# A graph layer with experts on one core: a new step grid for the job stages, one-hot rows made one by one, own buffers for the last job

## The diff under test

Step offsets of all stages get names and new values. A job's stages stand mostly on half bodies, jobs start 16 instead of 17 steps apart at steps that are multiples of 4, a job spans 47 instead of 34 steps, and its result is added at offset 43 instead of 31. The result buffer gets a third copy; the mixing product goes to bank 5 instead of 4, and its last addition (`base`) becomes a stage of its own. In `weigh` the maximum with 1 is left out (a 49th slot holds 1e-20 instead), two copies of single columns are left out, and each half body's 8 one-hot rows are written by eight instructions of 64 columns that compare and multiply, in place of two instructions of 512 columns. The last job has its own buffers for the three inputs of its last product. Before, the stages of a job stood at these offsets: graph product 2, norm 4 to 8, turned 10, logits, shared layer and experts 12 and 13, gates 14, 17 and 20, second layers 16, weights turned 24 and spread 26, gated 27, output 30, result 31.

```diff
-    EVERY = 17
+    EVERY = 16
     SAME_AT = {EXP0 - 2 + (5 * k) // 3: k for k in range(1, HALO)}
+    AT_Y, AT_MOMENTS, AT_ZN, AT_ZT, AT_LOG, AT_EA, AT_EB, AT_L2 = 5, 7, 11, 14, 16, 17, 20, 24
+    AT_GA, AT_GB, AT_GC, AT_GT, AT_SPREAD, AT_GATED, AT_OUT, AT_RES, AT_STORE = 17, 20, 22, 27, 29, 31, 42, 43, 46
+    SPAN = AT_STORE + 1
+    AT_SCALE, AT_QT, AT_MIX = 6, 13, 23
+    LEAD = AT_MIX - 6
+    AT_LN, AT_BASE = LEAD + AT_MOMENTS, LEAD + 11
+    AT_X, AT_BST = LEAD - 1, LEAD + 15
+    assert LEAD == EVERY + 1
     def summed(b):
...
-    MLP_AT, at = [], P2_AT[-1] + 28
+    MLP_AT, at = [], P2_AT[-1] + 31
     for n in range(PAIRS):
         at = max(at, summed((needed(n) - 1) // 2) + 8)
+        at = -(-at // 4) * 4
         MLP_AT.append(at)
-        at += EVERY if n < PAIRS - 2 else 9
+        at += EVERY if n < PAIRS - 2 else 12
     LASTJOB = PAIRS - 1
-    VERDICT = MLP_AT[-2] + 16
-    P3_AT = [t_ - 13 for t_ in [MLP_AT[0] - EVERY] + MLP_AT[:-1]]
-    END = MLP_AT[-1] + 34
+    VERDICT = MLP_AT[-2] + 30
+    P3_AT = [t_ - LEAD for t_ in [MLP_AT[0] - EVERY] + MLP_AT[:-1]]
+    END = MLP_AT[-1] + SPAN + 1
...
-        res = piece(2, 2, D)
+        res = piece(3, 2, D)
...
+        h2t_l, e2t_l, g5t_l = (front[:, BT * ROW + a_:BT * ROW + b_] for a_, b_ in (
+            (0, U2), (U2, U2 * (1 + NE // 2)), (U2 * (1 + NE // 2), U2 * (2 + NE // 2))))
+        e2t_l = e2t_l.rearrange("p (q n) -> p q n", q=NE // 2)
...
+        def gated_rows(job):
+            return (h2t_l, e2t_l, g5t_l) if isinstance(job, int) and job == LASTJOB else (h2t, e2t, g5t)
...
-                for n, o in due(step, P3_AT, 22):
-                    if o == 11:
+                for n, o in due(step, P3_AT, AT_BST):
+                    if o == AT_X:
                         if n:
                             sp.wait_ge(q_base, n)
                         else:
                             sp.wait_ge(c_tr, PAIRS)
                         sp.dma_start(x_in[0:U], pair_rows(x, n)).then_inc(q_x, 16)
-                    if o == 22:
+                    if o == AT_BST:
                         sp.wait_ge(q_base, n + 1)
                         sp.dma_start(pair_rows(base_dram, n), base_o[0:U]).then_inc(q_st, 16)
-                for n, o in due(step + 4, MLP_AT, 36):
+                for n, o in due(step + 4, MLP_AT, SPAN + 3):
                     if o == 0:
                         sp.wait_ge(g_st, 16 * needed(n))
                         load_agg(n, n)
-                    if o == 1:
+                    if o == 7:
                         sp.wait_ge(q_st, 16 * (n + 1))
                         load_rows(n, n)
-                    if o == 36:
+                    if o == AT_STORE + 4:
                         store_out(n, n)
...
                 act.wait_ge(f_2, job + 1)
-                act.wait_ge(f_o, job)
-                act.activation(h2t, bank[banks(job)[4]][:, 0:U2], ACT.Relu, bias=sb2_s[:, 0:1]).then_inc(f_h2, 1)
+                own_h2t, own_e2t, _ = gated_rows(job)
+                if own_h2t is h2t:
+                    act.wait_ge(f_o, job)
+                act.activation(own_h2t, bank[banks(job)[4]][:, 0:U2], ACT.Relu, bias=sb2_s[:, 0:1]).then_inc(f_h2, 1)
                 for q in range(NE // 2):
-                    last = act.activation(e2t[:, q], bank[banks(job)[2]][:, q * U2:q * U2 + U2], ACT.Relu, bias=eb2_s[:, q:q + 1])
+                    last = act.activation(own_e2t[:, q], bank[banks(job)[2]][:, q * U2:q * U2 + U2], ACT.Relu, bias=eb2_s[:, q:q + 1])
                 last.then_inc(f_e2, 1)
...
-                act.wait_ge(f_o, job)
-                act.copy(g5t[0:NE + 1], bank[banks(job)[4]][0:NE + 1, U2:2 * U2]).then_inc(f_gtc, 1)
+                own_g5t = gated_rows(job)[2]
+                if own_g5t is g5t:
+                    act.wait_ge(f_o, job)
+                act.copy(own_g5t[0:NE + 1], bank[banks(job)[4]][0:NE + 1, U2:2 * U2]).then_inc(f_gtc, 1)
...
+                    do(V.memset(found[:, b], 0.0))
                 do(V.tensor_tensor(eq, rows[:, :, :, 0], mine.unsqueeze(2).to_broadcast([P, n_, SLOTS]), ALU.is_equal))
                 do(V.tensor_tensor(pr, eq, rows[:, :, :, 1], ALU.mult))
-                if last:
-                    do(V.memset(found[:, b], 0.0))
                 do(V.tensor_reduce(found[:, b:b + 2, c0:c1:by], match[:, :, 0:n_], AX.X, ALU.add))
-                do(V.tensor_scalar(ratio[:, 0:n_], found[:, b, c0:c1:by], 1.0, None, ALU.max))
-                do(V.reciprocal(ratio[:, 0:n_], ratio[:, 0:n_]))
+                do(V.reciprocal(ratio[:, 0:n_], found[:, b, c0:c1:by]))
                 do(V.tensor_tensor(ratio[:, 0:n_], found[:, b + 1, c0:c1:by], ratio[:, 0:n_], ALU.mult))
                 do(V.tensor_tensor(wall[:, b, 1 + c0:1 + c1:by], wfw[:, b, c0:c1:by], ratio[:, 0:n_], ALU.add))
-                if hf == 1:
-                    t.mark(V.tensor_copy(wall[:, b, BT + 1:BT + 2], wall[:, b, BT:BT + 1]))
-                    do(V.tensor_copy(wall[:, b + 1, 0:1], wall[:, b, BT - 1:BT]))
                 if k >= 4:
                     dve.wait_ge(g_mm, 4 * (k - 3))
-                h = hot[:, k % 4]
-                def rows_hot(to, sl, count):
-                    do(V.tensor_tensor(to, iota64.unsqueeze(1).to_broadcast([P, count, WINDOW]),
-                                       rel[:, b, sl].unsqueeze(2).to_broadcast([P, count, WINDOW]), ALU.is_equal))
-                    return V.tensor_tensor(to, to, wall[:, b, sl].unsqueeze(2).to_broadcast([P, count, WINDOW]), ALU.mult)
+                def row_hot(i, c):
+                    if c == 0:
+                        w = wall[:, b - 1, BT - 1:BT]
+                    elif c == BT + 1:
+                        w = wall[:, b, BT:BT + 1]
+                    else:
+                        w = wall[:, b, c:c + 1]
+                    return V.tensor_scalar(hot[:, k % 4, i], iota64, rel[:, b, c:c + 1], w, ALU.is_equal, ALU.mult)
+                wide = list(range(2, 2 * LT + 1, 2)) + [0] if last else list(range(STEPS * hf, STEPS * hf + STEPS))
+                for i, c in enumerate(wide):
+                    if b or c:
+                        ins = row_hot(i, c)
+                ins.then_inc(g_hot, 1)
                 if last:
-                    t.mark(rows_hot(h[:, 0:LT], slice(2, 2 * LT + 1, 2), LT))
-                    rows_hot(h[:, LT:LT + 1], slice(0, 1), 1).then_inc(g_hot, 1)
-                    dve.wait_ge(v_own, t.count)
-                else:
-                    rows_hot(h, slice(STEPS * hf, STEPS * hf + STEPS), STEPS).then_inc(g_hot, 1)
...
                     dve.wait_ge(f_y, job + 1)
                     dve.wait_ge(f_bl, 16 * (job + 1))
@@ -1116,18 +1147,22 @@
...
+                    t.mark(V.tensor_copy(rbase[0:U], rstd[0:U, 0:2]))
+            def base(n):
+                dve.wait_ge(q_ln, 2 * n + 2)
+                dve.wait_ge(q_x, 16 * (n + 1))
+                t.settle()
+                if n:
+                    dve.wait_ge(q_st, 16 * n)
+                for s in range(2):
+                    t.mark(V.scalar_tensor_tensor(base_o[0:U, s], o_n[0:U, s], rbase[0:U, s:s + 1], x_in[0:U, s],
+                                                  ALU.mult, ALU.add))
+                t.settle()
+                V.tensor_tensor(base_o[0:U], base_o[0:U], gnnb_b[0:U].unsqueeze(1).to_broadcast([U, 2, D]),
+                                ALU.add).then_inc(q_base, 1)
...
-                    if o == 4:
-                        moments(n + 1 if n + 1 < PAIRS else None, n, n % 2)
-                    mixture(n, o, n % 2, n > 0)
+                    if o == AT_BASE:
+                        base(n)
+                for n, o in due(step, MLP_AT, SPAN):
+                    if o == AT_MOMENTS:
+                        moments(n + 1 if n + 1 < PAIRS else None, n, n % 3)
+                    mixture(n, o, n % 3, n > 0)
...
+            t.mark(V.memset(match[:, 0, :, SLOTS:], 1e-20))
+            do(V.memset(match[:, 1, :, SLOTS:], 0.0))
...
                 if n == 0:
                     pe.wait_ge(k_cp, 2 * QUADS)
+                else:
+                    pe.wait_ge(q_trc, n)
...
                 else:
-                    pe.wait_ge(f_e2, earlier(17, P3_AT[n] + 14, 0))
+                    pe.wait_ge(q_ln, 2 * n)
+                    pe.wait_ge(f_ra, earlier(AT_EA, P3_AT[n] + AT_MIX, 0))
+                    pe.wait_ge(f_e2g, earlier(AT_SPREAD, P3_AT[n] + AT_MIX, 0))
...
-                        last = M(bank[4][0:U, s * D:s * D + D], q_t[:, k, s * U:s * U + U], mix_w[:, k], start=(k == 0),
+                        last = M(bank[5][0:U, s * D:s * D + D], q_t[:, k, s * U:s * U + U], mix_w[:, k], start=(k == 0),
...
-            def experts1(job, half, last):
+            def experts1(job, half, last, mixes):
                 if not last:
                     pe.wait_ge((f_e2g, f_gtc)[half], job)
+                    if half == 0:
+                        pe.wait_ge(q_ln, 2 * mixes)
                 elif half:
```

(102 more changed lines are left out.)

53 lines of the change are left out of this document (27 added, 26 removed).

## What the kernel has to compute

```python
# x (6250, 256); src, dst, edge_type (106250,), edges sorted by dst
xn = layernorm(x)
w = alpha[edge_type, 0]
support = xn @ weight
gnn = segment_sum(w[:, None] * support[dst], src, 6250)
gnn = gnn + segment_sum(w[:, None] * support[src], dst, 6250) + bias
q, k, v = heads(xn @ Wqkv)                 # 8 heads of 32
q = softmax(q, -1) * SCALE; k = softmax(k, nodes)
mix = layernorm_gamma((q @ (k^T v)) @ Wout)
x = x + gnn + mix
z = layernorm(x)
shared = relu(relu(z @ sW1 + sb1) @ sW2 + sb2) @ sW3 + sb3
all_out = experts(z, eW1, eb1, eW2, eb2, eW3, eb3)   # 4 experts, two hidden layers
top2 weights of softmax(z @ gW + gb), softmaxed again, weigh the experts
return x + shared + gated
```

## Baseline

| | |
|---|---|
| time, median of 3 | 1389.49 us |
| profiled execution | 1398.07 us, span 1396.4 us |
| TensorE busy | 1038.3 us (74%) |
| VectorE busy | 927.6 us (66%) |
| GpSimd busy | 899.1 us (64%) |
| ScalarE busy | 403.6 us (29%) |
| chain that ended last | PE 48%, DVE 36%, issue 5%, DMA 5%, ACT 4% |
| from 600 to 1200 us: GpSimd idle before a gather | 117.6 us put down to issue, 75.9 us to the sums on TensorE |
| granted TensorE clock, mean | 0.819 |

### Its profile

How to read it: one execution, slowest core, us unless ns; L and a number is a source line. 1 busy time by engine, 2 the same in 40 slices (tenths; PEclk the granted TensorE clock), 3 DMA queues, 4 the chain that set the end, 5 groups by cost and what they waited for, 6 DMA issues and landing times.

```text
span 1396.4 us, 17099 instructions
## 1 busy us (share of the span) xinstructions
PE 1038.3 (74%) x5052; PEld 692.2 (50%) x5052; DVE 927.6 (66%) x2824; ACT 403.6 (29%) x1543; POOL 899.1 (64%) x900
## 2 busy tenths in 40 slices
PE   5158878845788777986778977788667896778877
PEld 3143456623556444654445644465444564445554
DVE  7553786598775586675876658667587665767731
ACT  6462351212223222232221322223222132222321
POOL 4576777777777765677666676667766667666200
PEclk9569998966897878887888787888787878788867
DMA  7786566756666655555555565555555556555310
GB/s 172 195 244 169 161 186 198 210 169 172 173 177 184 172 158 146 159 169 168 148 165 158 157 172 153 151 157 171 168 145 167 158 156 178 150 147 159 86 32 16
DMA packets 128227, 222.53 MB, mean 159 GB/s; under 512 B 26058, under 2 KB 86371, under 8 KB 128132
## 3 DMA queue, kind: packets, MB, share of 16 engines
q0 software_dynamic: 54752, 152.23, 39.4%
q1 hardware_dynamic: 73236, 69.18, 17.3%
q10 hardware_dynamic: 144, 0.01, 0.0%
HBM read 188.52 MB, written 32.82 MB: 159 GB/s over the span
## 4 chain that ended last, share of the span: by engine, by line
PE 48%; DVE 36%; issue 5%; DMA 5%; ACT 4%; SPq 1%; DVEq 0%; ACTq 0%
PE bank L1451 12%; PE bank L1560 5%; PE bank L1573 5%; PE bank L1611 4%; DVE found L1063 4%; DMA xn_in<-table 3%; PE bank L1597 3%; DVE hot L1076 3%; PE bank L1430 3%; PE bank L1403 3%; PE bank L1551 3%; PE bank L1609 2%; DVE match L1060 2%; DVE hot L1078 2%; PE bank L1474 2%
## 5 line engine op out<-in xcount | busy, mean ns | idle before, releaser
L611 POOL DMA_INDIRECT gath<-table,cols x831 | 835.2, 1005 | 359.5 <-issue 239.4
L1451 PE MATMUL bank<-gath,hot 128*64 128x256 f32 x1898 | 298.0, 466 | 192.8 <-DVE hot L1078 192.8
L1451 PEld LDWEIGHTS bank<-gath,hot 128*64 128x64 f32 x1898 | 151.5, 164 | 311.7 <-DVE hot L1078 210.9
L752 ACT ACTIVATE region<-bank,head 125x32 f32<-125x32 f32 x400 | 107.2, 285 | 253.9 <-DVE head L1156 253.9
L1215 DVE TENSOR_TENSOR region<-bank,region 125x512 f32<-125x512 f32 x25 | 17.3, 692 | 201.1 <-PE bank L1611 201.1
L1063 DVE TENSOR_REDUCE found<-match 128x14 f32<-128x672 f32 (+1 forms) x119 | 101.3, 852 | 4.1
L1573 PE MATMUL bank<-region 128*128 128x250 f32 x400 | 97.6, 389 | 0.0
L1573 PEld LDWEIGHTS bank<-region 128*128 128x128 f32 x400 | 81.0, 203 | 11.4
L1076 DVE TENSOR_TENSOR hot<-iota_w,rel 128x512 f32<-128x512 f32 (+1 forms) x120 | 82.4, 686 | 4.3 <-PE bank L1451 0.3
L1078 DVE TENSOR_TENSOR hot<-hot,wall 128x512 f32<-128x512 f32 (+1 forms) x120 | 82.4, 687 | 4.1
L788 ACT ACTIVATE region<-bank,eb_s 128x250 f32<-128x250 f32 x100 | 41.5, 466 | 150.4 <-PE bank L1573 150.4
(11 more groups left out here) (241 smaller groups left out, 1674.3 us busy)
## 6 DMA issues: line engine op xcount, KB each, us to landing
gath<-table,cols POOLq DMA_INDIRECT x831
agg_dram<-s_out SPq DMA_DIRECT2D x119, 64.0 KB
xn_in<-table SPq DMA_DIRECT2D x25, 250.0 KB
region<-in_x_dram SPq DMA_DIRECT2D x25, 250.0 KB
base_dram<-region SPq DMA_DIRECT2D x25, 250.0 KB
region<-agg_dram SPq DMA_DIRECT2D x25, 250.0 KB
region<-base_dram SPq DMA_DIRECT2D x25, 250.0 KB
out_dram<-region SPq DMA_DIRECT2D x25, 250.0 KB
```

The lines of the kernel that those rows point to most:

```text
L611: pool.indirect_dma_start(gath[:, BT * par + i], None, table[0:N, :], bass.IndirectOffsetOnAxis(ap=cols[:, b, i:i + 1], axis=0)).then_inc( ...
L752: last = act.activation(q_e[0:U, s, h * DH:(h + 1) * DH], bank[6][0:U, s * D + h * DH:s * D + (h + 1) * DH], ACT.Exp, bias=head[0:U, 0, i: ...
L1451: last = M(bank[par][WINDOW * h:WINDOW * h + WINDOW, 0:D], hot[:, k % 4, i], gath[:, slot, 0:D], start=(s == (1 if b == h == 0 else 0)), s ...
```

## Forecast, written ahead of the run

GpSimd's waiting of about 120 us, mostly for sums, was taken to bound the loop's gain. Terms of 35, 15 and 3 us summed to 53 us, from 1389 to 1336 us, range 1296 to 1378 us.

## Timing with the edit

Run time went down by 4.4%.

| | before | after |
|---|---|---|
| time, median of 4 | 1392.74 us | 1329.38 us (1324.66 to 1340.09) |
| ratio | 1 | 0.9556, interval 0.9488 to 0.9623 |
| profiled execution | 1398.07 us, span 1396.4 us | 1340.09 us, span 1338.4 us |
| VectorE busy | 66% | 72% (957.9 us) |
| granted TensorE clock, mean | 0.819 | 0.876 |

The kernel is faster by about 63 us (1392.74 - 1329.38). VectorE does more work, 957.9 us instead of 927.6.

The account below looks back on a forecast made before the run.

Parts of the forecast that it names:

- its waiting of 120 us for sums: Loop of half bodies: GpSimd's wait before gathers, about 120 us, bounds the gain; some 1270 us is the lowest possible time.
- the new lookup takes 0.6 us of VectorE's work out of every half body: VectorE's lookup: 0.6 us less a half body, some 70 us over 119, about half meeting waiting sums: 35 us gain.
- wider offsets let stages find their operands ready: Stages in the engines' queues: each finds its operand ready, so fewer queues stand still; 15 us gain.
- the last job's own buffers bring 3 us: End of kernel: the last job's second-layer activations no longer wait for the product of the job before; 3 us gain.
- no work moves behind the last sum except in order: End of kernel: job starts end at the same last step, so only the order of work there changes; no size given.
- the strongest way to be not faster: TensorE's queue: new waits stall 2 to 3 us a job, eight instructions cost as two; about 1405 us; slower: chance 0.10.

## Looking back

### Why the prediction was right in the time and wrong in the sum

The main cause: the new step grid puts other work of TensorE beside VectorE's longest block of a job. This block is the norm (6.4 us in the trace, 730.2 to 736.6), and every lookup behind it, which makes the one-hot rows that TensorE's sums need, comes that much later. In the new grid TensorE has the second layers and the output product of an earlier job to do meanwhile, and the last addition of the mixing part is taken out of the block. Of TensorE's long waits (13 of 7.7 to 9.6 us between 400 and 1150 us) one of 9.0 us is left, though its waits for one-hot rows add up to as much as before (202.8 us in the whole kernel against 192.8). What it gains is 35 us of busy time for the same 5052 matmuls (1038.3 to 1003.5 us, granted clock 0.876 instead of 0.819) and 24 us of all its waits together (352.1 to 328.3), in which the wait of the product that spreads the experts' weights fell from 36 to 5 us between 400 and 1150 us. GpSimd waits 80.3 us for freed tiles instead of 113.9.

The grid with its banks and buffers alone, with the old lookup, took 1317.4 us against 1389.1. In the full change, moving only the output product and its addition nine steps earlier gave 1388.2 us, and moving only the last addition of the mixing part back ahead of the lookup gave 1387.8 us. Each takes the whole gain away, so the change needs both, and their sizes don't add. That these two placements would be enough without the rest of the grid was not tried.

Point by point, against the prediction of 1336 us:

- That GpSimd is nearest to full and that its waiting of 120 us for sums bounds the gain in the loop: no run goes against it. The best kernel measured had 28.8 us of that wait left and took 1317 us. In the change the wait fell by 34 us, and another 26 us came from gathers of 973 instead of 1005 ns, for which the forecast had no term.
- That the new lookup takes 0.6 us of VectorE's work out of every half body (four steps, one group of sums) and brings 35 us: wrong, the step that failed. The forecast priced eight small instructions at 1.1 to 1.2 us, from two neighbouring small ones that started 0.08 us apart. Those had 4 columns and constants as operands. The eight with 64 columns and two per-partition operands took 1.93 us, start to start 0.23 us ((1.93 - 0.31) / 7, with 0.31 us for the last), against 1.42 for the two wide ones. Leaving out the maximum (0.2 us) and the copies did not make up for it: with the new lookup alone put into the kernel before, the lookup and its one-hot rows took 4.53 us a half body instead of 4.39, so 0.14 us more and not 0.6 less. That kernel was slower, 1399.6 us instead of 1389.1 (ratio 1.0084, 1.0048 to 1.0119).
- That wider offsets let stages find their operands ready, for 15 us: right in direction, too small and for the wrong reason. The room alone brings nothing: the same offsets shifted by two steps against the half bodies took 1526.2 us, with the mixing product and the output product each on the other side of the sums. What brings the gain of about 72 us is which stage of one engine stands beside which of the other.
- That the last job's own buffers bring 3 us: not shown. Without them, and with the last job four steps later, 1340.1 us were measured, with an interval that overlaps the change's (0.9625, 0.9542 to 0.9708, against 0.9556, 0.9488 to 0.9623).
- That no work moves behind the last sum except in order: the stretch from the last gather to the end got 8 us longer, 102 us instead of 94, and from the end of the last sums 3 us longer (74.5 instead of 71.6). With the output product nine steps earlier it took 93 us from the last gather, which points at the later output product without separating it.
- That, as the strongest way to be not faster, three jobs in flight might stall TensorE's queue, while the eight instructions cost as much as two: the second half came true and cost about 12 us. The first didn't: between 400 and 1150 us TensorE's waits for anything but one-hot rows fell from 51.5 to 22.3 us. The 1405 us named for this case don't follow from its 2 to 3 us a job, which over 25 jobs are 50 to 75 us.

So the time fell near the forecast by luck: a term of 35 us that should have been a loss of about 12 was offset by a term of 15 us that should have been about 72.

### What to carry to other kernels

Where engines work through fixed queues and hand results to each other every few microseconds, compare per half period what stands in each queue: a long block on one engine needs independent work of about the same length beside it on the other, and what the block reads (here the mixing product) goes early enough that the block need not wait for it. Try a shift of all offsets by one or two steps and a move of the last stage before you cut work; here such moves cost 58 to 197 us, and the rewritten inner operations changed it by 12. Look at the busy time of the matmuls beside the waits: here more than half of the gain stood there. Price small instructions from rows with the same operand kinds and about the same columns.

### What the runs showed of the hardware

- Eight VectorE instructions of 64 fp32 columns with two per-partition operands started 0.23 us apart though none needed another's result, where small ones of 4 columns with constants started 0.08 us apart. Columns and kind of operand were not told apart. The Trainium skill, page "VectorE: DVE Perf Modes", section "The TRN2 errata — SBUF-src ops pay a fixed extra latency per instruction", says that a large tile pays this latency once and many small tiles pay it each time. This case's trace agrees: going once over 512 columns took 0.69 us in one instruction and 1.93 us in eight, though those eight did a comparison and a product at once.
- A gather issued by GpSimd took 990 to 1010 ns in the mean in the four kernels whose one-hot rows are made by two-input operations of 512 columns, and 965 to 976 ns in the six with one-input operations of 64 columns. So the difference of some 30 ns goes with the form of the lookup; whether the width, the number of inputs or something else makes it isn't settled.
- After a stall of 8.17 us the 16 matmuls of a half body took 3.68 us at a granted clock of 0.50, the lower level (1.2 GHz), and 1.95 us at 1.00, the upper (2.4 GHz), where TensorE had been at work before. The page "TensorE: Matmul & The Clock Gate" of the Trainium skill, section "HAM oscillation — how this bites in real kernels", describes a kernel whose bursts start at the lower clock after each long wait; the trace agrees.
